# Attention scores by pairs of heads in 32-row tiles, with a reordered tile pipeline, in a vision tower on one core

### Which function is being tuned?

```python
h = _L0_tok_ref(x, W, b)
h = _layernorm(h + _L0_attn_ref(h, ...))
h = _layernorm(h + _L0_ffn_ref(h, ...))
# attention, per head (d = 16):
kv = jnp.einsum('blhd,blhe->blhde', k, v)
F_t = jnp.cumsum(exp_s[..., None] * kv, axis=1)     # and G_t with s_i, H_t with 1
M = alpha[..., None] * F_t + beta[..., None] * G_t + gamma[..., None] * H_t
out = jnp.einsum('blhd,blhde->blhe', q, M)
var = jnp.mean(jnp.square(out - mu), axis=-1, keepdims=True)
out = (out - mu) / jnp.sqrt(var + 1e-05)
return out.reshape(B, L, D) @ Wo.T
# experts: each takes its best 98 tokens
topk_score, topk_ids = jax.lax.top_k(sigmoid(x @ gate_weight.T).T, capacity)
```

### What was edited?

`q_exp` and its products on VectorE and GpSimd are gone. ScalarE writes q twice out of PSUM, once with the odd and once with the even heads set to zero (`q_pair`), and k once (`kT`). A score matmul then covers one pair of heads over 32 rows; there are six to a tile of tokens, three each for two groups, and the three start at rows 0, 32 and 64 and write three banks. The scaling of the variance and the EPS move into the two square roots of ScalarE. The last step of the first layer norm moves from VectorE to ScalarE. The order of work in the loop and the drain changes on all engines, with normalise_o, residual and the layer norm of a tile an iteration or two earlier, and shared-expert matmuls stand between the steps of the drain.

```diff
@@ TensorE
-                for g, heads_of in enumerate((((0, 0, 4),), ((0, 4, 6), (1, 0, 2)), ((1, 2, 6),))):
-                    if j >= 1:
-                        pe.wait_ge(p_ready, 3 * (j - 1) + g + 1)
-                    at = 0
-                    for rows, first, end in heads_of:
-                        pe.wait_ge((q_exp_ready, q_exp_pool)[rows], j + 1)
-                        n = (end - first) * TT
-                        last = pe.matmul(bank[g][0:TT, at:at + n], qkT[:, j % 2, (2 + rows) * TT:(3 + rows) * TT],
-                                         q_exp[:, j % 2, rows, first * TT:end * TT], start=True, stop=True)
-                        at += n
-                    last.then_inc(score_done, 1)
+                for g in range(2):
+                    for p in range(PAIRS):
+                        if j >= 1 and g == 0:
+                            pe.wait_ge(p_ready, PAIRS * (j - 1) + p + 1)
+                        rows = slice(p * KP, (p + 1) * KP)
+                        last = pe.matmul(bank[p][0:TT, g * 2 * TT:(g + 1) * 2 * TT], kT[rows, j % 2, g, :],
+                                         q_pair[rows, j % 2, :, g, :], start=True, stop=True)
+                        if g == 1:
+                            last.then_inc(score_done, 1)
...
             for i in range(1, NT):
                 if i >= 2:
                     scores(i)
+                if i >= 3:
+                    if i == 3:
+                        pe.wait_ge(coef_ready, 1)
+                    turn_o(i - 3)
                 attend(i - 1)
                 if 3 <= i + 2 < NT:
                     turn_qk(i + 2)
                 if i >= 3:
-                    if i == 3:
-                        pe.wait_ge(coef_ready, 1)
-                    turn_o(i - 3)
-                if i >= 4:
-                    project_o(i - 4)
-
+                    project_o(i - 3)
+
+            turn_o(NT - 3)
             attend(NT - 1)
+            project_o(NT - 3)
             turn_h1(0)
...
+            turn_h1(NT - 4)
+            pe.wait_ge(ws_in, 32)
+            shared_part(0, 0, 0)
+            shared_part(0, 0, 1)
             turn_o(NT - 1)
-            turn_h1(NT - 4)
-            logits(3)
+            shared_part(0, 1, 0)
             project_o(NT - 1)
             turn_h1(NT - 3)
             logits(NT - 4)
-            pe.wait_ge(ws_in, 32)
-            shared_part(0, 0, 0)
+            shared_part(0, 1, 1).then_inc(shared_gu, 1)
             logits(NT - 3)
             turn_h1(NT - 2)
+            shared_part(1, 1, 0)
+            logits(NT - 2)
+            shared_part(1, 1, 1)
             turn_h1(NT - 1)
-            logits(NT - 2)
             logits(NT - 1)
-            shared_part(0, 0, 1)
-            for m in range(2 * FSK - 2):
+            pe.wait_ge(h1T_ready, NT)
+            shared_part(1, 0, 0)
+            shared_part(1, 0, 1).then_inc(shared_gu, 1)
+            for m in range(2, 2 * FSK - 2):
                 shared(m)
@@ ScalarE
-                act.copy(qkT[:, j % 2, :], bank[3][0:DK, 0:4 * TT]).then_inc(qkT_ready, 1)
+                q_ps = bank[3][0:DK, 0:2 * TT].rearrange("p (g t) -> p g t", g=2)
+                for n in range(2):
+                    act.activation(q_pair[:, j % 2, n, :, :], q_ps, ACT.Copy, scale=cst[0:DK, C_PM + n:C_PM + n + 1])
+                act.copy(kT[:, j % 2, :, :], bank[3][0:DK, 2 * TT:4 * TT].rearrange("p (g t) -> p g t", g=2))\
+                    .then_inc(qkT_ready, 1)
...
-                act.activation(o_var[:, j % SMALL, H:2 * H], o_var[:, j % SMALL, 0:H], ACT.Sqrt).then_inc(ostd_ready, 1)
+                act.activation(o_var[:, j % SMALL, H:2 * H], o_var[:, j % SMALL, 0:H], ACT.Sqrt,
+                               bias=cst[0:TT, C_EPS:C_EPS + 1], scale=1.0 / DH).then_inc(ostd_ready, 1)
...
+            def normalise_r(j):
+                act.wait_ge(r1_bias, j + 1)
+                act.activation(h1[:, j, :], r1[:, j % SMALL, :], ACT.Identity, bias=mv1[:, j % SMALL, 4:5],
+                               scale=mv1[:, j % SMALL, 3:4]).then_inc(h1_ready, 1)
...
             for i in range(1, NT):
+                if i >= 3:
+                    copy_oT(i - 3)
+                square_o(i - 1)
                 if 3 <= i + 2 < NT:
                     copy_qkT(i + 2)
-                if i >= 3:
-                    copy_oT(i - 3)
-                if i >= 5:
-                    root_r(i - 5)
                 if i >= 2:
                     root_o(i - 2)
-                square_o(i - 1)
+                if i >= 4:
+                    root_r(i - 4)
+                    normalise_r(i - 4)
@@ GpSimd
             for j in range(NT):
-                if j + 2 < NT:
-                    expand_q(j + 2)
                 sum_mix(j)
@@ VectorE
-            expand_q(0)
             invert_norm(NT - 1)
-            expand_q(1)
...
-            expand_q(2)
...
-                link(dve.tensor_reduce(o_var[:, j % SMALL, 2 * H:3 * H], heads(o_sq[:, j % 2, :]), AX_X, ALU.add))
-                dve.tensor_scalar(o_var[:, j % SMALL, 0:H], o_var[:, j % SMALL, 2 * H:3 * H], 1.0 / DH, EPS, ALU.mult, ALU.add)\
-                    .then_inc(ovar_ready, 1)
+                dve.tensor_reduce(o_var[:, j % SMALL, 0:H], heads(o_sq[:, j % 2, :]), AX_X, ALU.add).then_inc(ovar_ready, 1)
...
-            def normalise_r(j):
+            def scale_r(j):
                 dve.wait_ge(r1_std, j + 1)
                 link(dve.reciprocal(mv1[:, j % SMALL, 3:4], mv1[:, j % SMALL, 2:3]))
-                dve.tensor_scalar(h1[:, j, :], r1[:, j % SMALL, :], mv1[:, j % SMALL, 0:1], mv1[:, j % SMALL, 3:4],
-                                  ALU.subtract, ALU.mult).then_inc(h1_ready, 1)
+                dve.scalar_tensor_tensor(mv1[:, j % SMALL, 4:5], mv1[:, j % SMALL, 0:1], -1.0, mv1[:, j % SMALL, 3:4],
+                                         ALU.mult, ALU.mult).then_inc(r1_bias, 1)
 
             for i in range(1, NT):
-                if 3 <= i + 1 < NT:
-                    expand_q(i + 1)
-                if i >= 3:
-                    normalise_o(i - 3)
-                if i >= 5:
-                    residual(i - 5)
-                if i >= 6:
-                    normalise_r(i - 6)
                 if i >= 2:
                     mask(i)
+                    variance_o(i - 2)
+                if i >= 4:
+                    residual(i - 4)
                 combine(i - 1)
                 if i >= 2:
-                    variance_o(i - 2)
...
+                    normalise_o(i - 2)
+                if i >= 4:
+                    scale_r(i - 4)
```

More of the change, by code:

```diff
@@ L40 @@
 G6 = 6
+PAIRS = G6 // 2
+KP = 2 * DH
 EPS = 1e-5
@@ L54 @@
 C_SIN = C_COS + DH
-C_HM = C_SIN + DH
-C_T = C_HM + G6
+C_PM = C_SIN + DH
+C_T = C_PM + 2
 C_RT = C_T + 1
-C_N = C_RT + 1
+C_EPS = C_RT + 1
+C_N = C_EPS + 1
 P_B, P_TAU, P_N = 0, D, D + H
@@ L148, in build @@
         v3 = sa("v3", [TT, 2, (H + 1) * 3 * DH])
-        qkT = sa("qkT", [DK, 2, 4 * TT])
-        q_exp = sa("q_exp", [DK, 2, 2, G6 * TT])
+        kT = sa("kT", [DK, 2, 2, TT])
+        q_pair = sa("q_pair", [DK, 2, 2, 2, TT])
         pT = sa("pT", [TT, 2, H * TT])
@@ L160, in build @@
         bn1 = sa("bn1", [TT, SMALL, 6])
-        mv1 = sa("mv1", [TT, SMALL, 4])
+        mv1 = sa("mv1", [TT, SMALL, 5])
         attention.close()
@@ L205, in build @@
                              "coef_ready", "gate_exp", "norm_sqrt", "vcoef_ready"))
-        qkT_psum, qkT_ready, q_exp_ready, score_done, p_ready, v3_ready, att_psum, mix_ready = (
-            sem(n) for n in ("qkT_psum", "qkT_ready", "q_exp_ready", "score_done", "p_ready", "v3_ready",
+        qkT_psum, qkT_ready, score_done, p_ready, v3_ready, att_psum, mix_ready = (
+            sem(n) for n in ("qkT_psum", "qkT_ready", "score_done", "p_ready", "v3_ready",
                              "att_psum", "mix_ready"))
@@ L212, in build @@
             "r1_var", "r1_std", "r1_ready", "h1_ready", "h1T_psum", "h1T_ready"))
-        wo_in, wproj_hi_ready, wproj_lo_ready, h0T_hi_ready, q_exp_pool, v3_zero = (sem(n) for n in (
-            "wo_in", "wproj_hi_ready", "wproj_lo_ready", "h0T_hi_ready", "q_exp_pool", "v3_zero"))
+        wo_in, wproj_hi_ready, wproj_lo_ready, h0T_hi_ready, v3_zero, r1_bias = (sem(n) for n in (
+            "wo_in", "wproj_hi_ready", "wproj_lo_ready", "h0T_hi_ready", "v3_zero", "r1_bias"))
         ws_in, wp2_in, ones_ready = sem("ws_in"), sem("wp2_in"), sem("ones_ready")
@@ L247, in heads @@
             return ap.rearrange("p (h e) -> p h e", h=n)
[L249 to L258, removed]
         pieces = (slice(0, F), slice(AB, AB + F), slice(F, AB))
@@ L430, in scores, with slot @@
                     pe.wait_ge(h0T_ready, NT)
-                for g, heads_of in enumerate((((0, 0, 4),), ((0, 4, 6), (1, 0, 2)), ((1, 2, 6),))):
-                    if j >= 1:
-                        pe.wait_ge(p_ready, 3 * (j - 1) + g + 1)
-                    at = 0
-                    for rows, first, end in heads_of:
```

(121 more changed lines are left out.)

### What did one profiled run look like?

The page is one execution under the profiler, slowest core; times in us unless marked ns, Lnnn a source line. Parts: engine busy times, 40 slices in busy tenths (PEclk is TensorE's granted clock), DMA queues, the critical chain, the costliest instruction groups (busy, mean ns, idle before and its releaser), DMA issues. The chain is left out here.

```text
span 258.4 us, 4455 instructions
## 1 busy us (share of the span) xinstructions
PE 228.7 (88%) x1486; PEld 190.2 (74%) x1486; DVE 193.9 (75%) x468; ACT 123.2 (48%) x271; POOL 117.2 (45%) x112
## 2 busy tenths in 40 slices
PE   2589999679899987999995799999999999999960
PEld 2469988447688876755673679899999998988860
DVE  1866999999999998539995177777777777777263
ACT  4254644341232214224653467667776667775403
POOL 0464543365699752001898724235344555432100
PEclk9968999959999999556999899999999999999996
DMA  7818997000000000110031266999999999541402
GB/s 242 264 47 246 387 418 311 0 0 0 3 1 4 16 16 18 47 31 1 3 107 77 62 175 221 315 329 298 339 315 320 310 328 330 138 118 12 105 3 93
DMA packets 12803, 39.07 MB, mean 151 GB/s; under 512 B 2735, under 2 KB 6222, under 8 KB 10736
## 3 DMA queue, kind: packets, MB, share of 16 engines
q1 hardware_dynamic: 9822, 35.59, 39.5%
q0 software_dynamic: 2560, 2.66, 5.5%
q10 hardware_dynamic: 402, 0.57, 0.6%
HBM read 35.76 MB, written 3.06 MB: 150 GB/s over the span
## 5 line engine op out<-in xcount | busy, mean ns | idle before, releaser
L1324 DVE TENSOR_TENSOR w_lo<-wgu_sb,w_hi 128x768 fp32r<-128x768 f32 x42 | 40.5, 964 | 18.2 <-ACT w_hi L846 18.2
L1029 POOL DMA_INDIRECT y_rows<-o_exp,row_i x14 | 23.0, 1646 | 44.2 <-DMA y_rows<-o_exp,row_i 33.1
L846 ACT CAST w_hi<-wgu_sb 128x768 fp32r<-128x768 f32 x48 | 39.9, 834 | 0.0
L673 PE MATMUL bank<-wd_sb,hidT 128*98 128x192 f32 x192 | 33.9, 326 | 0.3 <-ACT hidT L890 0.3
L673 PEld LDWEIGHTS bank<-wd_sb,hidT 128*98 128x98 f32 x192 | 31.1, 165 | 0.9 <-issue 0.5
L619 PE MATMUL bank<-w_hi,x_hi 128*98 128x384 f32 x64 | 23.5, 367 | 1.0 <-DVE x_lo L1318 1.0
L1331 DVE TENSOR_TENSOR hid<-silu_g,bank 98x384 f32<-98x384 f32 x32 | 17.6, 550 | 7.3 <-ACT silu_g L883 7.3
L1013 POOL DMA_INDIRECT xg<-h_rows,row_i x16 | 18.6, 1160 | 9.0 <-DMA y_rows<-y_base 4.5
L883 ACT ACTIVATE silu_g<-bank 98x384 f32<-98x384 f32 x32 | 15.7, 492 | 13.8 <-DVE hid L1331 8.8
L890 ACT COPY hidT<-bank 128x294 f32<-128x294 f32 x32 | 12.9, 405 | 18.8 <-PE bank L643 16.8
L619 PE MATMUL bank<-w_hi,x_lo 128*98 128x384 f32 x64 | 21.6, 338 | 0.0
(11 more groups left out here) (202 smaller groups left out, 547.2 us busy)
## 6 DMA issues: line engine op xcount, KB each, us to landing
wgu_sb<-w_gu SPq DMA_DIRECT2D x16, 1152.0 KB, 6.9
wd_sb<-w_d SPq DMA_DIRECT2D x16, 576.0 KB, 7.8
x_sb<-x SPq DMA_DIRECT2D x7, 294.0 KB, 3.0
h_rows<-h SPq DMA_DIRECT2D x8, 73.5 KB
y_rows<-y_base SPq DMA_DIRECT2D x1, 588.0 KB
y<-y_rows SPq DMA_DIRECT2D x1, 588.0 KB, 4.4
wp_sb<-w_patch SPq DMA_DIRECT2D x2, 288.0 KB, 4.2
wsgu_sb<-ws_gu SPq DMA_DIRECT2D x1, 576.0 KB, 5.4
```

Source lines behind the costliest of these rows:

```text
L673: last = pe.matmul(bank[5][0:CAP, 0:D], hidT[:, c, :], wd_sb[:, last_k, c, :], start=(c == 0), stop=(c == FK - 1))
L846: act.copy(w_hi[:, k % 2, cols], wgu_sb[:, k, cols]).then_inc(w_hi_ready, 1)
L1029: pool.indirect_dma_start(y_dram, bass.IndirectOffsetOnAxis(ap=row_i[:, e:e + 1], axis=0), o_exp[:, e % OSLOTS, :], None, compute_op=ALU.a ...
L1324: dve.tensor_tensor(w_lo[:, k % 2, cols], wgu_sb[:, k, cols], w_hi[:, k % 2, cols].bitcast(F32), ALU.subtract).then_inc(w_lo_ready, 1)
```

### How long did it take before?

| | |
|---|---|
| time, median of 3 (lowest to highest) | 259.68 us (259.63 to 261.28) |
| profiled execution: its time / its span | 260.25 us / 258.4 us |
| TensorE matmuls busy | 228.7 us (88%) |
| VectorE busy | 193.9 us (75%) |
| ScalarE busy | 123.2 us (48%) |
| GpSimd busy | 117.2 us (45%) |

### What was expected?

The prediction took TensorE and VectorE, both full at 5.27 us a tile, as the bound, then a new VectorE wait. Sum: 259.7 + 8.6 (wait) - 2.3 (head) - 4.5 (drain) + 1.5 (clock) = 263.0 us, range 256.5 to 269.

### Faster or slower?

New time over old: 1.1216, so slower.

The changed kernel takes 291.65 us (290.69 to 292.91, 4 runs) against 259.75: 1.1216 times the time before, interval 1.1151 to 1.128. The prediction said 263.0 us, 256.5 to 269.

What follows compares the result with a forecast made beforehand.

Steps and rivals of the forecast that it cites:

- The clock term: Attention loop: a TensorE only some 60% busy may lose clock, as it did in the drain; +1.5 us.
- The drain, -4.5 us: Drain after the loop, TensorE at 0.50 clock: one tile less of lag and filler matmuls save 4.5 us, by estimate.
- The wait, +8.6 us: Loop: VectorE idles after each combine until ScalarE's root; four iterations at +1.7 and two at +0.9 us.
- TensorE's score time: Loop, TensorE: most score time leaves if three 32-row tiles run side by side; both engines then fit in about 4 us.
- The head, -2.3 us: Head, before the loop: three q_exp products leave, saving 2.3 us.
- The other side, 256 us: Strongest opposing case: wait after combine nearer 2 us, shortened head and drain give 8 to 9 us, ending at 256 us.
- "Slower": Whole kernel: predicted sign, slower by over 1%, chance 0.53; within 1% had 0.27, faster by over 1% had 0.20.

### Why was the prediction wrong?

The main cause of the 32 us is TensorE's clock: it stood at 0.50 from 49 to 154 us, through the whole attention loop and the drain. Its price shows best in the changed kernel with its new wait removed (VectorE's for a root on ScalarE, below). That took 284.14 us at 0.50; with two throw-away matmuls of 128 rows and 360 columns a tile on top (fillers, whose result nobody uses), the one of four executions that was profiled had the clock at 1.00 through loop and drain and took 259.87. That is 24 us less with more work: 8.2 in five tiles of the loop and 13.2 in the drain.

In the loop the 32-row score matmuls are enough to lose the clock: they did not bring it up as the 96-row ones had. With nothing but those scores put into the kernel before, the time rose from 258.8 to 276.7 us at 0.50; two 128-row fillers a tile on top brought the clock to 1.00 and the time to 257.0, while the same fillers on 32 rows left 0.50 and 294.9. They are not the only way to lose it. With the scores of before put back into the changed kernel the loop ran at 1.00 but for a stretch between 75 and 85 us; yet the kernel took 285.41 us, only 6.2 less than the changed one, since the wait held a tile at 7.99 us instead of 5.27 and the drain stood at 0.50 all the same. The losses overlap: the new scores alone cost 18 us, the new order alone 27, both together 32.

The prediction came to 263.0 us by adding up terms for the head, the loop and the drain. Against the stages of the two profiles, which do not match its terms to the last instruction:

| stage | forecast, us | measured, us |
|---|---|---|
| head, to the mask of tile 2 | -2.3 | +0.9 |
| loop, five tiles to the mask of tile 7 | +8.6 for a wait, +1.5 for the clock | +16.6 |
| drain, from there to the top-k | -4.5 | +14.7 |
| rest | 0 | -1.6 |

- The clock term, +1.5 us for a TensorE "only some 60% busy in the loop" that "may lose clock there, as it did in the drain", is the step that failed. It was far too small (24 us as measured above), left out the drain, and had the wrong condition: with the wait gone and TensorE busy 50.00 of 50 us from 60 to 110 us, the clock was still 0.50. The row of the drain that it stood on already showed TensorE busy 9.92 of 10 us at 0.50, though the clock had fallen there after a stretch with 3.69 of 5 us busy. What the trace of the kernel before held besides was on which matmuls the clock had come back: 4.21 us of 96-row scores. The matmuls of attend, the product with v, have 98 rows and are kept by the change, and did not do it; why not, no run shows.
- The drain, -4.5 us for one tile less of lag and for shared-expert matmuls between its steps, had the wrong sign: from the last mask to the top-k it went from 21.9 to 36.5 us. Of the 14.7 us, 7.0 come from those shared-expert matmuls, which stand ahead of the last tiles' steps at half clock: with them behind the logits it took 29.5. With the clock held at 1.00, the matmuls left in and the wait removed, it took 21.7. One tile less of lag gave nothing: with seven fillers in either drain to hold the clock, the new order took 21.8 us, its clock at 1.00 but for the last 3, and the old one 19.2.
- The wait, +8.6 us, was right in kind and size: VectorE stands still behind its part of a tile's sum until GpSimd has done the rest, and ScalarE has squared, made three copies and taken the root. The six waits were put at 16.4 us (four of 3.0, two of 2.2 without copies) and measured 16.5 (4.21, with a table load of 1.28 us on ScalarE in it, three of 2.80 and two of 1.96). Putting the root ahead of the square gave 7.5 us back.
- TensorE's score time, most of which was to leave: right at equal clock. The 96-row scores took 2.14 us a tile at 1.00, and three 32-row tiles 0.91 where fillers held the clock; mostly at half clock it was 4.21 and 1.64. The Trainium skill ("TensorE: Matmul & The Clock Gate", Part 3) says that matmuls in distinct row groups run side by side, with 3.07 times measured for four; the trace agrees for three, with 2.4 to 2.6 times. But with the clock lost, 2.14 us became 1.64 and not 0.91, and attend went from 2.24 to 4.20.
- The head, -2.3 us, came out as +0.9: the mask of tile 2 waited 1.82 us for scores that stood behind attend at half clock. With fillers that lifted the clock, in the kernel before with the new scores alone, it started 1.9 us earlier than before.
- The other side, 256 us, needed a wait nearer 2 us and 8 to 9 us from head and drain. The wait was mostly 2.80, and head and drain cost 15.6 us. With wait, clock and drain all repaired the new order reached 256.7, 0.995 of the time before on its chip.

"Slower" came true, and the wait was part of the reason; most of the loss came from the clock.

### What carries over to other kernels?

A matmul that gets shorter by using fewer rows can cost the clock of everything around it, as it did here: look in the trace for which matmuls brought the granted clock back, and ask whether they are still there after the change. When a loop is full at a granted clock of 0.50, more work may shorten it: one or two throw-away 128-row matmuls a tile are a cheap test. Work moved into a drain to fill it delays what stands behind it on the same engine; price it at the clock of that stretch. Read the orders of two in-order engines side by side: here VectorE waited for ScalarE's root, the root stood behind a square, and the square waited, by way of GpSimd, for VectorE's own last step. The price of such a ring can be summed from single durations.

### What did the runs show of the hardware?

With the 32-row scores alone put into the kernel before, TensorE was busy 70.00 of 70 us from 60 to 130 us and its clock read 0.50, 1.2 GHz, throughout. Most of that work in the loop was float32 matmuls of 32 rows x 196 columns and of 98 rows x 96 columns. Fillers of 360 columns lifted the clock on 128 rows (loop at 1.00) and not on 32 (loop at 0.50, 294.9 against 257.0 us). Rows are not the whole of it: in the changed kernel's drain matmuls of 96 rows x 392 columns, in pieces of 1.6 to 2.9 us between narrower ones, left 0.50, and an unbroken block of them that began at 147.33 us had 1.00 back soon after 154. Tripled 32-row scores gave 298 to 300 us in three of four executions, at a mean clock of 0.80, and 261.8 in one, at 0.93: one program had two times 37 us apart.
